# The last two groups' norm: eps and mean on VectorE, group 14's step on ScalarE, and the verdict read earlier

### What does this kernel compute?

```python
h = x
e_k = leaky_relu(einsum('bid,bjd->bij', h * a_k[:, 0], h), 0.2)      # k = 0..3
scores = where(adj == k + 1, e_k, -9e15)                              # k = 0..3
alpha = softmax(scores, axis=-1)
y = x + einsum('bij,bjd->bid', alpha, h)
out = (y - mean(y)) / sqrt(var(y) + 1e-5)                             # over the 128 features
```

### What does the change do?

VectorE adds eps to the variance of the last two groups and subtracts the mean itself in group 15; GpSimd keeps only the power for them. Group 14's norm is done by ScalarE as scale times y plus shift, where VectorE makes shift = -mean times rstd. SyncE waits for the verdict and reads it after it has issued the last store and before it waits for the stores.

```diff
@@ -68,6 +68,7 @@
     PAIR = 2 * P
+    LAST_RSTD = ((0, slice(0, G)), (1, slice(0, 2)), (1, slice(2, G)))
 
@@ -261,10 +267,15 @@
 
-        def general(eng, per_batch, per_tile):
+        def read_verdict(eng):
 
             eng.wait_ge(verdict_ready, 1)
-            rows = eng.value_load(verdict[0:1, 0:1])
+            return eng.value_load(verdict[0:1, 0:1])
+
+        def general(eng, per_batch, per_tile, rows=None):
+
+            if rows is None:
+                rows = read_verdict(eng)
             with eng.If(rows > 0):
@@ -326,8 +337,9 @@
                 k = slice(2 * pair, 2 * pair + 2)
-                sp.wait_ge(normed_ready, LAST_G + 1 + pair)
+                sp.wait_ge(pair_normed, pair + 1)
                 sp.dma_start(out_g[LAST_G][:, k], normed[:, LAST_G % 2, k]).then_inc(last_stored, 16)
+            rows = read_verdict(sp)
             for slot in range(2):
@@ -349,7 +361,7 @@
             sp.sem_inc(g_done, 1)
-            general(sp, load_x, tile)
+            general(sp, load_x, tile, rows)
 
@@ -407,19 +419,19 @@
 
-            def find_rstd(r, g, nth, k):
+            def find_rstd(r, g, k):
 
                 b = g % 2
                 pool.wait_ge(moments_ready, due(r, PERIOD, G * g + k.stop))
                 if g >= 1:
 
-                    pool.wait_ge(normed_ready, due(r, GROUPS, g if g < LAST_G - 1 else g - 1))
+                    pool.wait_ge(normed_ready, due(r, GROUPS, g))
                 own_turn(pool, r, pool_turn)
                 nc.gpsimd.tensor_scalar(negmean[:, b, k], moments[:, b, k, 0], -1.0, 0.0, ALU.mult, ALU.add) \
                     .then_inc(norm_step, 1)
                 nc.gpsimd.tensor_scalar(rstd[:, b, k], moments[:, b, k, 1], EPS, 1.0, ALU.add, ALU.mult) \
                     .then_inc(norm_step, 1)
-                pool.wait_ge(norm_step, due(r, 3 * GROUPS, 3 * nth + 2))
+                pool.wait_ge(norm_step, due(r, 3 * GROUPS, 3 * g + 2))
                 nc.gpsimd.tensor_tensor(rstd[:, b, k], rstd[:, b, k], minus_half[:, k], ALU.pow).then_inc(norm_step, 1)
@@ -440,7 +452,7 @@
                 b = g % 2
-                find_rstd(r, g, g, slice(0, G))
+                find_rstd(r, g, slice(0, G))
                 pool.wait_ge(norm_step, due(r, 3 * GROUPS, 3 * g + 3))
@@ -471,9 +483,10 @@
 
-            find_rstd(0, LAST_G - 1, LAST_G - 1, slice(0, G))
-            find_rstd(0, LAST_G, LAST_G, slice(0, 2))
-            find_rstd(0, LAST_G, LAST_G + 1, slice(2, G))
+            for nth, (b, k) in enumerate(LAST_RSTD):
+                pool.wait_ge(raised, nth + 1)
+                nc.gpsimd.tensor_tensor(rstd[:, b, k], rstd[:, b, k], minus_half[:, k], ALU.pow) \
+                    .then_inc(last_rstd_ready, 1)
 
@@ -814,6 +827,13 @@
             copy_pair(1)
+            act.wait_ge(shift_ready, 1)
+
+            act.wait_ge(stored[0], 16 * ((LAST_G - 1) // 2) + 16)
+            for k in range(G):
+                ins = nc.scalar.activation(normed[:, 0, k], y[:, 0, k], ACT.Identity, bias=shift[:, k:k + 1],
+                                           scale=rstd[:, 0, k:k + 1])
+            ins.then_inc(normed_ready, 1)
 
@@ -982,26 +1002,36 @@
 
-            def norm_last(g, nth, tiles):
-
-                dve.wait_ge(norm_step, 3 * nth + 3)
-
-                slot = g % 2
-                dve.wait_ge(stored[slot], 16 * (g // 2) + 16)
-                for k in tiles:
-                    ins = nc.vector.tensor_scalar(normed[:, slot, k], y[:, g % 2, k], negmean[:, g % 2, k:k + 1],
-                                                  rstd[:, g % 2, k:k + 1], ALU.add, ALU.mult)
-                ins.then_inc(normed_ready, 1)
+            def raise_variance(t, nth):
+
+                b, k = LAST_RSTD[nth]
+                dve.wait_ge(moments_ready, t + 1)
+                nc.vector.tensor_scalar(rstd[:, b, k], moments[:, b, k, 1], EPS, None, ALU.add).then_inc(raised, 1)
+
+            def norm_pair(pair):
+
+                dve.wait_ge(last_rstd_ready, 2 + pair)
+
+                dve.wait_ge(stored[1], 16 * (LAST_G // 2) + 16)
+                for k in range(2 * pair, 2 * pair + 2):
+                    ins = nc.vector.tensor_scalar(normed[:, 1, k], y[:, 1, k], moments[:, 1, k, 0:1],
+                                                  rstd[:, 1, k:k + 1], ALU.subtract, ALU.mult)
+                ins.then_inc(pair_normed, 1)
 
             last = G * LAST_G
             invert(0, LAST_G - 1)
             finish(range(last - G, last))
+            raise_variance(last - 1, 0)
             invert(0, LAST_G)
-            for pair in range(2):
-                finish(range(last + 2 * pair, last + 2 * pair + 2))
-            norm_last(LAST_G - 1, LAST_G - 1, range(G))
-            norm_last(LAST_G, LAST_G, range(2))
-            norm_last(LAST_G, LAST_G + 1, range(2, G))
+            finish(range(last, last + 2))
+            raise_variance(last + 1, 1)
+            dve.wait_ge(last_rstd_ready, 1)
+            nc.vector.scalar_tensor_tensor(out=shift[:], in0=moments[:, 0, :, 0], scalar=-1.0, in1=rstd[:, 0],
+                                           op0=ALU.mult, op1=ALU.mult).then_inc(shift_ready, 1)
+            finish(range(last + 2, last + G))
+            raise_variance(last + 3, 2)
+            norm_pair(0)
+            norm_pair(1)
 
```

More of the change, by code:

```diff
@@ L118, in gat_residual_norm @@
         negmean = sb("negmean", [P, 2, G])
+        shift = sb("shift", [P, G])
         lifted = sb("lifted", [P, TB])
@@ L181, in gat_residual_norm @@
         normed_ready = sem("normed_ready")
+        raised = sem("raised")
+        last_rstd_ready = sem("last_rstd_ready")
+        shift_ready = sem("shift_ready")
+        pair_normed = sem("pair_normed")
         odd_step = sem("odd_step")
```

### What does the profiler show before the change?

How to read it: one execution, slowest core, us unless ns; L and a number is a source line. 1 busy time by engine, 2 the same in 40 slices (tenths; PEclk the granted TensorE clock), 3 DMA queues, 4 the chain that set the end, 5 groups by cost and what they waited for, 6 DMA issues and landing times.

```text
span 266.2 us, 5568 instructions
## 1 busy us (share of the span) xinstructions
PE 254.9 (96%) x1542; PEld 207.6 (78%) x1542; DVE 231.5 (87%) x607; ACT 212.2 (80%) x385; POOL 213.1 (80%) x288
## 2 busy tenths in 40 slices
PE   7979999999999999999999999999999999999990
PEld 6759787878878877888878878888878788788780
DVE  0988988997999989899899979899899969898475
ACT  3598979897898969887897979888798978787610
POOL 1356997978499998998889999899979999896473
PEclk9997999999999999999999999999999999999997
DMA  5999844264376842666457753849438457010112
GB/s 175 331 367 349 275 166 158 72 223 137 123 233 204 270 165 74 212 234 195 159 160 238 228 164 86 266 166 266 159 100 241 174 153 245 0 41 2 39 39 84
DMA packets 34439, 46.41 MB, mean 174 GB/s; under 512 B 1648, under 2 KB 26224, under 8 KB 34416
## 3 DMA queue, kind: packets, MB, share of 16 engines
q1 hardware_dynamic: 34272, 46.14, 53.6%
q10 hardware_dynamic: 144, 0.00, 0.0%
HBM read 41.95 MB, written 4.19 MB: 173 GB/s over the span
## 4 chain that ended last, share of the span: by engine, by line
PE 89%; ACT 4%; DVE 3%; DMA 1%; issue 1%; SPq 0%; DVEq 0%
PE turned L577 20%; PE S L553 19%; PE mix L604 14%; PE S L561 9%; PE mix L612 6%; PE mix L610 6%; PE mix L611 6%; PE aux L643 2%; PE aux L514 2%; ACT probs L760 1%; PE S L604 1%; DMA x_turn<-in_x_dram 1%; PE turned L514 1%; DVE normed L992 1%; ACT probsT_hi L770 1%
## 5 line engine op out<-in xcount | busy, mean ns | idle before, releaser
L373 POOL TENSOR_SCALAR adj_sb<-adj_sb 128x1024 f32<-128x1024 int32 x64 | 77.5, 1211 | 19.9 <-DMA adj_sb<-in_adj_dram 9.4
L577 PE MATMUL turned<-ident,probs 128*128 128x128 f32 x512 | 77.3, 275 | 2.0 <-ACT probsT L770 1.4
L577 PEld LDWEIGHTS turned<-ident,probs 128*128 128x128 f32 x512 | 62.1, 142 | 18.8 <-issue 8.1
L760 ACT ACTIVATE probs<-masked,negmax 128x1024 f32<-128x1024 f32 x64 | 74.4, 1162 | 1.3 <-DVE negmax L871 0.8
L752 ACT COPY leaky<-S 128x896 f32<-128x896 f32 (+7 forms) x63 | 40.4, 641 | 23.2 <-PE S L561 16.3
L932 DVE TENSOR_TENSOR probsT_lo<-turned,probsT_hi 128x512 fp32r<-128x512 f32 x64 | 43.9, 686 | 12.0 <-ACT probsT_hi L770 11.1
L846 DVE SCALAR_TENSOR_TENSOR leaky<-S,leaky 128x896 f32<-128x896 f32 (+7 forms) x63 | 45.8, 727 | 8.9 <-ACT leaky L752 8.6
L871 DVE CUSTOM_DVE_ANT_0 masked<-leaky,adj_sb,oldmin 128x896 f32<-128x896 f32 (+6 forms) x56 | 50.5, 901 | 1.3
L770 ACT CAST probsT_hi<-turned 128x512 fp32r<-128x512 f32 x64 | 38.6, 603 | 10.3 <-PE turned L577 10.1
L604 PE MATMUL mix<-probsT,x_sb 128*128 128x512 f32 x90 | 43.6, 593 | 0.0
L858 DVE CUSTOM_DVE_ANT_0 masked<-S,adj_sb 128x128 f32<-128x128 f32 (+6 forms) x56 | 38.0, 679 | 0.0
(11 more groups left out here) (89 smaller groups left out, 430.3 us busy)
## 6 DMA issues: line engine op xcount, KB each, us to landing
adj_sb<-in_adj_dram SPq DMA_DIRECT2D x31, 1024.0 KB, 5.1
x_sb<-in_x_dram SPq DMA_DIRECT2D x8, 512.0 KB, 6.4
out_dram<-normed SPq DMA_DIRECT2D x15, 256.0 KB, 5.5
x_turn<-in_x_dram SPq DMA_DIRECT2D x7, 512.0 KB, 3.7
adj_sb<-in_adj_dram SPq DMA_DIRECT2D x2, 512.0 KB, 6.5
x_turn<-in_x_dram SPq DMA_DIRECT2D x2, 256.0 KB, 3.3
out_dram<-normed SPq DMA_DIRECT2D x2, 128.0 KB, 2.2
a_sb<-in_L_gnn_a_dram SPq DMA_DIRECT2D x3, 0.5 KB, 7.0
```

The costliest lines, as they stand in the source:

```text
L373: nc.gpsimd.tensor_scalar(mask[:, t % RA], adj_sb[:, t % RA], -1.0, BIG, ALU.add, ALU.mult) \
L577: mm = nc.tensor.transpose(turned[:, half, k * P:(k + 1) * P], probs[:, t % 2, j * P:(j + 1) * P], ident[:])
L760: nc.scalar.activation(probs[:, t % 2], masked[:, t % 2], ACT.Exp, bias=negmax[:, c:c + 1], scale=-1.0, accum_out=rowsum[:, c:c + 1]).then ...
```

### What were the times without the change?

| | before |
|---|---|
| median of 3 runs | 268.84 us (268.55 to 268.84) |
| the profiled execution's own time | 267.98 us |
| its span | 266.2 us |
| PE busy | 254.9 us (96%) |
| DVE busy | 231.5 us (87%) |
| ACT busy | 212.2 us (80%) |
| POOL busy | 213.1 us (80%) |
| PE, last mix of group 15 ends | 258.7 us |
| ACT, last copy of a mixed pair (128x256), starts, takes | 258.74, 0.37 us |
| POOL, power for group 14 (128x4), starts, takes | 258.25, 1.01 us |
| DVE, residual of the last pair, starts | 259.64 us |
| SyncE issues the stores of group 13, of group 14 | 257.61, 261.91 us |
| DVE writes the verdict, starts, takes | 263.26, 0.15 us |

### What happened to the run time?

About level: a run takes 0.37% less time than it did.

| | before | after |
|---|---|---|
| median of 22 runs each | 268.80 us | 267.76 us |
| lowest and highest | 267.91, 270.80 | 266.85, 271.14 |
| ratio of after to before | | 0.9963, 95% interval 0.9945 to 0.9981 |
| profiled execution's own time | 267.98 us | 266.85 us |
| its span | 266.2 us | 264.6 us |

The change made the kernel faster by 1.0 us; the interval is 0.5 to 1.5 us. The medians are over all executions, and the ratios leave out those more than 1.5% above the fastest of their kernel: 271.14 us of the change, and 328.87 and 525.65 us of the kernel with group 14's norm alone on ScalarE, for which no cause is known.

A forecast was written before the change was run, and what follows sets the result against it. TensorE sets the pace until its last transposes, taken as fixed; the change acts on the last six microseconds. Gains of 0.4, 0.5 and 0.3 sum to 1.2 us, 268.84 to 267.6; forecast 267.7 us, range 267.1 to 268.4.

The forecast's parts named there:

- The chain, 0.4: Last small steps before the stores: VectorE adds eps itself, last norm steps end at about 262.5 instead of 262.91, 0.4 gained.
- The transfer, 0.5: Final stores: group 14 leaves earlier, last 128 KB finds queues empty, 1.7 to landing instead of about 2.2, 0.5 gained.
- The read, 0.3: Tail after the stores: verdict's read lies beneath them, branch and closing barrier remain; 0.3 us gained, the least certain term.
- The doubt that the other engines' reads might hold the end up: Kernel's end: some gain may fail to show, as other engines read the verdict after VectorE's copy; no size given.
- The fear of ScalarE: Group 14's norm: table load or late shift holds pair stores until after 263.5, about 269.5 us; slower 0.04.
- The forecast 260.7: ScalarE, idle since 259.1, should finish group 14's norm near 260.7, ahead of VectorE's pairs.

The follow-up runs named there:

- the read alone: Kernel before with only SyncE's verdict read moved to after issuing the last store, ahead of the wait for the stores: 267.71 us, ratio 0.9957.
- both moves without the read: The change with the verdict read put back late, after the wait for all stores: 268.18 us, ratio 0.9974 to the kernel before.
- ScalarE alone: Kernel before with only group 14's norm moved to ScalarE; eps and negmean stay on GpSimd, verdict read late: 268.34 us, ratio 0.9957.
- eps alone: Kernel before with only eps and the mean moved to VectorE; group 14's norm stays on VectorE, verdict read late: 269.04 us, ratio 0.9996.

### Why was the prediction right, and what in it was rough?

The forecast was 267.7 us, about 1.2 us down, as a sum of three gains in the last microseconds: 0.4 from a shorter chain of small steps, 0.5 from the last store landing sooner, 0.3 from the verdict's read lying under the stores. Measured were 267.76 us and 1.0 us down (0.5 to 1.5). In the two profiles, counted from ScalarE's last copy of a mixed pair, which the change doesn't touch, the end came 1.28 us earlier. The total came out well partly by luck: one term was too large, one too small, and a cost of 0.3 us outside the recorded span had no term at all.

**What made the kernel faster, the main cause.** Two things shortened the end. Reading the verdict under the stores took SyncE's read of 0.47 us off the path behind them: with this alone the tail from that copy was 6.97 us against 7.46, so it gives 0.5. The two moves of arithmetic together, with the read late, gave 6.75, so they give 0.7; all three, as in the change, gave 6.18. But all three kernels in which ScalarE norms group 14 spent 0.34 us more on average outside the recorded span (2.16 against 1.82 us). Off the moves' 0.7 that leaves about 0.4. So of the time gained the read is about half or a little more, though it was forecast as the smallest term.

**The chain, 0.4: right in size.** The prediction took GpSimd's two small steps and group 14's four norm steps off the path to the last store. VectorE's last norm step ended 4.17 us after that copy before and 3.77 after. What the prediction put too simply is how the two moves share it: it did not say that each alone would do nothing there. Before, two chains were as late as each other: GpSimd's power ended at 262.23, and VectorE, which ran eight norm steps without a gap from 260.78, came to the last pair at 262.32. With only eps and the mean moved, the power ended 0.37 earlier, counted from the copy, and the last norm step 0.21 later. With only group 14 moved, VectorE waited 0.89 us for the power and ended 0.05 earlier. Only both together gave 0.40.

**The transfer, 0.5: the mechanism holds, the size was 0.34 to 0.4.** The prediction took the last store's 2.2 us from issue to landing down to 1.7, as group 14's store leaves a microsecond earlier and the queues are empty; it was 1.8, and group 14's store left 0.79 earlier. The end of the transfers came 0.74 earlier, 0.40 of it from the last issue. It also said that the last 128 KB would find the queues empty; they were just about to be. In the change the three stores still run as one block of 1.9 us, because the last issue came earlier too; a real gap in the transfers shows only in the kernel with group 14 alone on ScalarE, where the last issue is late. There the transfers ended 0.40 earlier with the last norm step where it was, which shows that group 14's early store is a gain of its own. The Trainium skill's page "DMA: Bandwidth & Descriptors", section "Anatomy of one DMA — SWDGE (gpsimd) path", says of transfers issued from GpSimd that most of a fixed cost of about 2 us is the receipt of the last write. For these stores, issued by SyncE, the trace shows another split: in the change the last byte moved near 263.65 and the store landed at 264.0 (262.22 + 1.8), so 0.4 behind the last byte, while the first byte of the block came 0.9 after group 14's issue (260.80 to 261.7). Here the larger share is ahead of the data.

**The read, 0.3: too small, it was 0.5.** The prediction moved the read under the stores and took 0.3 for it, as no row was seen to show it. The trace has one: before, SyncE's read (TENSOR_LOAD) takes 0.47 us from 265.3, behind its wait for the stores, and the branch and the closing barrier follow. Behind the last transfer the span lasted 1.5 us in all four kernels that read the verdict late, and 1.0 in both that read it early. There the read took 0.54 us (the change) and 0.75 us (the read alone) and was over 0.8 and 0.9 us before the landing. The doubt that the other engines' reads might hold the end up didn't come true: VectorE's, the longest, ends near 263.5 in the change, before the landing at 264.0. The Trainium skill's page "DMA: Bandwidth & Descriptors", section "Latency and other measured facts", puts the floor of a `tensor_load` at about 600 ns; SyncE's took 0.47 us in all four kernels that read late, which is less, and the measurement decides.

**The fear of ScalarE.** The strongest way to a slower kernel was a table load or a late shift that holds the stores up. No table load stands in the timeline between the copy and the norm steps. The shift came a little late: it was there at 259.10, ScalarE had waited 0.34 us for it, and its four steps took 1.65 us and ended at 260.78, which is 2.36 after the copy's start. The forecast 260.7 was on the clock of the profile before, 1.96 after the copy, so this step ended 0.4 later than forecast. It held nothing up: VectorE's last norm step ended 1.41 later still. What ScalarE's part did cost lies outside the span, where the prediction had nothing.

**What stays open.** What the 0.34 us outside the span are spent on isn't seen. By the ratios the read alone and group 14 alone on ScalarE are each 1.2 us faster (0.4 to 1.9), more than their tails say (0.5 and 0.4); more of their executions ran without an early fall of TensorE's clock, and why isn't shown. The split by parts rests on one profile of each kernel; the stretches that should agree (the block's end with and without the read, the 1.5 and the 1.0 behind it) do so within 0.06 us.

### What carries over to other kernels?

When two engines reach the last step at the same time, taking work from one shows nothing at that step, or a small loss, and taking it from both pays: look which engine would wait next before a part is thrown out as useless. At the end of a kernel, ask when the first of the final stores is issued as well as the last, as they share the queues. Put reads and waits that don't depend on the stores ahead of the wait for them, and measure such changes from an event that they can't move. Look at the time outside the recorded span as well: it took back half of what moving work to another engine gained here.

### What did the runs show of the hardware?

The part of the kernel that no version touches moved the start of ScalarE's last copy of a mixed pair (A) by 1.3 us between the profiles of the six kernels (258.33 to 259.62), more than the whole change. Part of it is TensorE's clock. Between 16 and 18 us TensorE was busy only 0.5 to 0.7 of 2 us in all six profiles. In three of them (the read alone, both moves without the read, the change) the granted clock stayed at 1.00, that is 2.4 GHz; in the other three (before, ScalarE alone, eps alone) it then fell to its lower level, 1.2 GHz, for about three microseconds. Windows of the change, and behind them of the kernel with eps alone (stretch, length, busy time of PE, PEld, DVE, ACT and POOL, granted clock, DMA share, GB/s):

```profile
16.00:18.00 2.00, 0.66 (x4) 0.23 (x2) 1.85 (x5) 2.00 (x6) 1.04 (x1) 1.00 1.15 336
...
20.00:22.00 2.00, 1.48 (x11) 1.11 (x9) 1.85 (x6) 2.00 (x6) 0.40 (x1) 1.00 1.02 349
22.00:24.00 2.00, 1.89 (x15) 1.86 (x16) 1.85 (x5) 1.90 (x5) 1.92 (x2) 1.00 0.92 334
```

```profile
16.00:18.00 2.00, 0.59 (x4) 0.16 (x2) 1.85 (x5) 2.00 (x6) 1.04 (x1) 1.00 1.13 341
...
20.00:22.00 2.00, 2.00 (x9) 1.60 (x8) 1.84 (x5) 1.12 (x4) 0.46 (x1) 0.50 0.88 318
22.00:24.00 2.00, 2.00 (x14) 1.97 (x14) 1.14 (x2) 1.76 (x4) 1.88 (x2) 0.77 0.99 330
```

The first store of the loop was issued at 74.05, 74.09 and 74.13 us in the three without the fall, and at 74.52, 74.72 and 74.90 in the three with it: 0.4 to 0.85 us, in the same instructions. That difference, 0.39 between before and the change, stands beside the 0.3 by which the two spans differ more than the tails. That a fall follows a gap in TensorE's work agrees with the Trainium skill's page "TensorE: Matmul & The Clock Gate", section "What's actually happening", by which "the default state is throttled, and activity releases the throttle". In these six profiles the same gap was followed by a fall three times, and three times not.
